# One ScalarE cast and one VectorE difference over 1024 columns in place of two each

### What is the reference?

```python
    base1 = x @ W1.T + b1
    u1 = jnp.einsum('nd,erd->ner', x, A1)
    ...
    for k in range(K):
        oh = jax.nn.one_hot(idx_topk[:, k], E, dtype=x.dtype)
        z1 = (u1 * oh[:, :, None]).reshape(N, E * R)
        h = act(base1 + z1 @ B1_rf * SCALING)
        u2 = jnp.einsum('nf,erf->ner', h, A2)
        z2 = (u2 * oh[:, :, None]).reshape(N, E * R)
        y = h @ W2.T + b2 + z2 @ B2_rf * SCALING
        res = res + w_topk[:, k:k + 1] * y
```

### Which lines change?

The cast of h1 no longer runs by itself between the scaling and the sum. One cast covers both halves of `hid` (1024 columns) once the sum is done, and one difference covers both halves of `gv_l`. The counters fall from two per step to one, and TensorE waits for the one difference.

```diff
             def hi(n, i):
 
-                act.wait_ge(v_d_.sem, v_d_.at(n, i + 1))
                 prior = (n, i - 2) if i >= 2 else (n - 1, i - 2 + NS)
                 if past(prior[0]):
                     act.wait_ge(w2_p.sem, w2_p.at(prior[0], prior[1] + 1))
-                act.activation(gv[0][:, i % 2, 1, :], hid[:, 1, i % 2, :], ACT.Copy).then_inc(hi_a.sem, 1)
                 act.wait_ge(g_d_.sem, g_d_.at(n, i + 1))
-                act.activation(gv[0][:, i % 2, 0, :], hid[:, 0, i % 2, :], ACT.Copy).then_inc(hi_a.sem, 1)
+                act.activation(gv[0][:, i % 2, :, :], hid[:, :, i % 2, :], ACT.Copy).then_inc(hi_a.sem, 1)
...
                 tt(h0, h0, h1, ALU.add).then_inc(g_d_.sem, 1)
-                dve.wait_ge(hi_a.sem, hi_a.at(n, 2 * i + 1))
-                tt(gv[1][:, i % 2, 1, :], h1, gv[0][:, i % 2, 1, :], ALU.subtract).then_inc(lo_d.sem, 1)
-                dve.wait_ge(g_d_.sem, g_d_.at(n, i + 1))
-                dve.wait_ge(hi_a.sem, hi_a.at(n, 2 * i + 2))
-                tt(gv[1][:, i % 2, 0, :], h0, gv[0][:, i % 2, 0, :], ALU.subtract).then_inc(lo_d.sem, 1)
+                dve.wait_ge(hi_a.sem, hi_a.at(n, i + 1))
+                tt(gv[1][:, i % 2, :, :], hid[:, :, i % 2, :], gv[0][:, i % 2, :, :], ALU.subtract).then_inc(lo_d.sem, 1)
...
             def second(n, i):
 
-                pe.wait_ge(lo_d.sem, lo_d.at(n, 2 * i + 1))
+                pe.wait_ge(lo_d.sem, lo_d.at(n, i + 1))
                 for k in range(2):
                     for b in range(2):
                         lora2(i, k, b, 1)
-                pe.wait_ge(lo_d.sem, lo_d.at(n, 2 * i + 2))
```

### Where does the old version spend its time?

One profiled execution on the slowest core, in us unless ns is written; L12 is line 12 of the kernel. 1 busy time (PEld: TensorE's weight loads), 2 busy tenths in 40 slices (PEclk: granted clock), 3 DMA queues, 4 the chain that ended last, 5 costly groups with the idle time before them and its releaser, 6 DMA issues.

```text
span 1349.9 us, 32640 instructions
## 1 busy us (share of the span) xinstructions
PE 1141.5 (85%) x12496; PEld 827.1 (61%) x12496; DVE 1127.6 (84%) x2034; ACT 716.1 (53%) x1354; POOL 520.1 (39%) x343
## 2 busy tenths in 40 slices
PE   2248989799898979989898898979989898998997
PEld 1146657566566756656576665756756575675764
DVE  5688989888898988889888897988889898988844
ACT  4446655365564546556464655636456454755442
POOL 3544352433335342343434325343433524333200
PEclk9999999999998999999899998999989999999998
DMA  7711030202103030120302003030200302010000
GB/s 234 254 68 43 2 126 2 109 16 78 47 0 125 0 109 16 46 79 0 125 0 109 16 8 117 0 113 12 99 25 0 125 0 109 16 64 17 2 17 16
DMA packets 31508, 79.01 MB, mean 59 GB/s; under 512 B 5232, under 2 KB 14064, under 8 KB 28784
## 3 DMA queue, kind: packets, MB, share of 16 engines
q1 hardware_dynamic: 31472, 78.52, 16.0%
HBM read 69.86 MB, written 8.65 MB: 58 GB/s over the span
## 4 chain that ended last, share of the span: by engine, by line
PE 36%; DVE 35%; issue 14%; ACT 10%; POOL 2%; DMA 1%; DVEq 1%; SPq 0%; ACTq 0%; POOLq 0%
PE y L847 15%; PE hid L847 13%; DVE hid L575 4%; DVE hid L573 4%; ACT gv_h L442 3%; PE u_lora L847 3%; PE ring L847 3%; DVE gv_l L580 2%; DVE uv L714 2%; DVE uv L716 2%; ACT hid L420 2%; DVE x L633 2%; DVE uc L761 2%; DVE Ct L592 2%; DVE uc L630 1%
## 5 line engine op out<-in xcount | busy, mean ns | idle before, releaser
L847 PE MATMUL hid<-xT_h,w_h 128*128 128x256 f16 x1024 | 280.3, 274 | 6.0 <-ACT hid L420 4.2
L847 PE MATMUL hid<-xT_l,w_h 128*128 128x256 f16 x1024 | 279.9, 273 | 0.0
L847 PE MATMUL hid<-xT_h,w_l 128*128 128x256 f16 x1024 | 279.8, 273 | 0.0
L420 ACT ACTIVATE hid<-hid,b1s 128x256 f32<-128x256 f32 x512 | 207.1, 474 | 89.3 <-PE hid L847 59.4
L847 PE MATMUL y<-w_h,gv_h 128*128 128x512 f16 x512 | 197.9, 386 | 0.0
L847 PE MATMUL y<-w_l,gv_h 128*128 128x512 f16 x512 | 197.7, 386 | 0.0
L847 PE MATMUL y<-w_h,gv_l 128*128 128x512 f16 x512 | 197.4, 386 | 0.0
L847 PE MATMUL u_lora<-a,gv_h 128*128 128x128 f16 x1024 | 165.1, 223 | 24.9 <-DVE gv_l L580 11.5
L847 PE MATMUL u_lora<-a,gv_l 128*128 128x64 f16 x1024 | 163.5, 195 | 0.0
L440 ACT ACTIVATE gv_h<-hid 128x512 f16<-128x512 f32 x128 | 80.6, 630 | 155.5 <-DVE hid L573 155.5
L400 POOL TENSOR_TENSOR st<-st,mhalf 128x16 f32<-128x16 f32 x32 | 102.5, 3202 | 123.2 <-DVE st L621 123.2
(11 more groups left out here) (191 smaller groups left out, 2875.4 us busy)
## 6 DMA issues: line engine op xcount, KB each, us to landing
decay<-mscr SPq DMA_DIRECT2D x16, 2048.0 KB, 7.3
xin<-in_x SPq DMA_DIRECT2D x16, 512.0 KB, 8.0
kin<-in_ctx_T SPq DMA_DIRECT2D x16, 512.0 KB, 9.0
vin<-in_ctx_tok SPq DMA_DIRECT2D x16, 512.0 KB, 4.8
out<-xoo SPq DMA_DIRECT2D x16, 512.0 KB, 2.8
hid<-in_w1t SPq DMA_DIRECT2D x2, 1024.0 KB, 5.9
xoo<-in_w2t SPq DMA_DIRECT2D x2, 1024.0 KB, 9.3
xoo<-in_w1t SPq DMA_DIRECT2D x1, 1024.0 KB, 9.1
```

Of the source, the lines that this page charges most:

```text
L420: act.activation(hid[:, int(second), i % 2, k * T:(k + 1) * T], H[i % 2][:, k * T:(k + 1) * T], ACT.Gelu_apprx_tanh, bias=b1s[:, 2 * i + k ...
L847: return pe.matmul(out_, l, r, start=start, stop=stop, skip_group_check=True)
```

### How long did it take before?

| | |
|---|---|
| time, median of 3 | 1352.85 us (1350.23 to 1354.53) |
| the profiled execution | 1351.76 us, span 1349.9 us |
| TensorE matmul busy | 1141.5 us, 85% of the span |
| VectorE busy | 1127.6 us, 84%, 2034 instructions |
| ScalarE busy | 716.1 us, 53%, 1354 instructions |
| GpSimd busy | 520.1 us, 39% |
| chain that ended last | PE 36%, DVE 35%, issue 14%, ACT 10% |

### Faster or slower?

The edit cost 7.7% of the run time.

The changed kernel took 1457.16 us (median of 4 runs, 1453.36 to 1459.15) against 1352.48 us before (median of 4 runs, one more than in the table of the kernel before): 1.0774 times as long, 95% interval 1.076 to 1.0788, or 104.7 us more. The profiled execution has a span of 1457.4 us.

A forecast was written before the change was run, and what follows sets the result against it. VectorE and TensorE were both taken as near full. The stall adds 0.99 us per step, 127 us of VectorE's stream; with about a third absorbed some 85 us land, giving 1438 us, range 1395 to 1468.

The forecast's parts named there:

- VectorE is the engine to watch and has little room: Steady part: VectorE busy 695.73 of 800 us, 87%, so little room for a stall; its idle time grows by about 145.
- the change trades start-ups for an overlap: Each step: a start-up saved on ScalarE and VectorE, the casts' overlap lost; stretch 3.86 us, 0.99 longer.
- the stall would lengthen VectorE's stream by 127 us: VectorE idle from the sum until the cast ends: 0.99 us per step over 16 x 8 steps, 127 us.
- the third: Share of the 127 us absorbed by VectorE's existing waits and parts paced by TensorE, so some 85 us land.
- The rival that TensorE sets the end and only the saved start-ups show: Slack hides VectorE's stall; about 0.1 us saved on each of 128 steps, about 1340 us; faster by over 0.3%: 0.04.

### Why the time grew, and what the prediction had right and wrong

The main cause: VectorE works its instructions off in order and was busy for 84% of the span before, and the change makes it stand still about 1.2 us at each of 128 steps, 153.2 us in all, while ScalarE casts 1024 columns. Before, the cast of h1 ran beside the sum and the cast of the sum beside the first difference, and VectorE waited 6.3 us in all. Three runs show it. With the merged instructions kept and only that wait taken away (by subtracting the high parts of the step before) the kernel took 1341.1 us. With no instruction merged and only the cast of h1 held back until after the sum it took 1411.7 us. With the difference left merged and the casts interleaved again it took 1388.5 us. The changed kernel took 1457.2 us and the one before 1352.5. In each of these runs the low parts also come earlier or later to TensorE; but VectorE's named waits for TensorE's results grew by only 10.5 us, so most of the 107.5 us more of span is not TensorE's lateness.

Point by point:

- That VectorE is the engine to watch and has little room: right. Its waits for the casts grew by 146.9 us and its busy time fell by 30.7, 116.2 us net, and the span grew by 107.5. Its idle time was forecast to grow by about 145 us and grew by 138.2.
- That the change trades start-ups for an overlap: right, with the lengths of the instructions near. The cast was put at 1.1 us and took 1.056 (mean), the difference at 1.25 and took 1.255; the stretch of a step was put at 3.86 us and measured 3.81, from 2.87. The saved busy time of VectorE was put at 17 us and was 30.7: 20 us are start-ups (128 times the difference between two medians of 0.692 and one of 1.225), the other 11 fit the long differences, which are shorter now (the longest was 2.379 us before, 1.714 after); why they are shorter is open. Durations flatter the merge, as each reaches into the next instruction: of two differences of 512 columns that don't wait, the second starts 0.61 us after the first, and the instruction behind one of 1024 columns starts after 1.14. That makes an estimated 0.08 us per step, 10 us in all, that VectorE's stream gains by the merge itself.
- That the stall would lengthen VectorE's stream by 127 us, and that about a third of it would be absorbed by waits that VectorE has anyway and by stretches paced by TensorE: the third is the step that failed. 9 of the 116 us net went into VectorE's other idle time, 7%, and these 9 are within the 10.7 us of idle time ahead of the two old differences that went away with them; the rest of its idle time rose from 205.3 to 207.3 us. So nothing is seen to have been absorbed, and 104.7 us landed where 85 were forecast. That the net gain was 116 and not 127 us made up for part of the miss, by luck, as 11 us of it come from the long differences, which the forecast didn't consider. The idea fits a smaller wait: with the cast of h1 held back alone VectorE's busy time and waits for the casts grew by 85.4 us and the span by 61.3; with two casts and one difference by 65.5 and 36.6. The part absorbed was neither a fixed share nor a fixed amount.
- Why less was absorbed in the full change is seen only in part. VectorE's named waits for TensorE's results were 26.2 us before, 28.9 with the cast of h1 held back alone, 21.6 with two casts and one difference, and 36.7 in the changed kernel: TensorE is late itself there. How much of that is its waiting for the later low parts (61.6 us ahead of the second LoRA products, 20.9 before) and how much its lower clock wasn't separated. The clock's mean alone doesn't go with the time: with two casts and one difference four executions had means of 0.931 to 0.970 and took 1385.8 to 1390.6 us, and the one at 0.931 was the shortest.
- The rival that TensorE sets the end and only the saved start-ups show (about 1340 us) was rightly held unlikely: it needed a VectorE that can stall for nothing. The same 1341 us came out once the stall was taken away.

That TensorE now waits for both halves at once is not the cause by itself: with that wait alone changed in the kernel before, the time was 1351.5 us.

The Trainium skill's page "Perfetto Trace Analysis", section "Optimizing Scalar/DVE Operations", says that larger operations can raise throughput if the engine is saturated, and that where ScalarE and VectorE aren't saturated but cause bubbles on other engines, breaking instructions up may let work finish sooner. Both fit the runs: without the wait the merged kernel took 10 us less than the one before, and ScalarE, busy for 48% of the changed kernel's span, held VectorE up with its one long cast, and with that cast broken into two again the kernel took 1388.5 us in place of 1457.2. The page "VectorE: DVE Perf Modes" of the Trainium skill, section "The TRN2 errata — SBUF-src ops pay a fixed extra latency per instruction", has the formula (N + 151) / 0.96 ns for a float32 add of N columns: 691 ns for 512 and, as an estimate by it, 1224 for 1024. The differences here subtract a float16 operand from a float32 one, and their medians, 692 and 1225 ns, agree.

### What carries over to other kernels?

Before two instructions are merged, ask what ran beside each of them: a merged producer hands over only when all of it is done, and an in-order consumer then stands still for its whole length (in the step looked at the cast took 1.06 us, the difference started 0.03 us behind its end, and VectorE had stood idle 1.18 us). Here the start-ups saved on VectorE were worth 20 us of busy time, some 10 us from start to start, and the lost overlap 147 us of waiting. The merge paid, by 10 us, where the consumer read something that was already there; other work put between the cast and the difference might do the same, which wasn't tried. And on an engine as full as this one count a new wait in full: in the runs with smaller waits other idle time gave back some of it, and with the full change none.

### What did the runs show of the hardware?

TensorE's granted clock fell to half after an idle stretch, and low stretches were more frequent in the changed kernel: of its windows of 4 us from 100 us on, 49 of 337 have a granted clock below 0.7, before 17 of 310, and without the wait 20 of 307. Windows of one pair in it (length, busy time of PE, PEld, DVE, ACT, POOL with counts, then the granted clock, DMA share and GB/s):

```profile
708.00:712.00 4.00, 0.00 (x0) 0.00 (x0) 3.96 (x3) 0.00 (x0) 4.00 (x3) 0.84 0.00 0
712.00:716.00 4.00, 3.18 (x16) 1.52 (x18) 2.71 (x6) 1.44 (x2) 0.03 (x1) 0.50 0.00 0
716.00:720.00 4.00, 4.00 (x38) 2.50 (x35) 3.97 (x8) 3.38 (x6) 0.00 (x0) 0.50 0.28 105
720.00:724.00 4.00, 4.00 (x30) 2.57 (x28) 2.35 (x6) 2.84 (x5) 2.48 (x3) 0.88 0.07 26
...
768.00:772.00 4.00, 1.49 (x11) 0.83 (x10) 2.78 (x3) 2.08 (x5) 3.13 (x4) 1.00 0.00 0
772.00:776.00 4.00, 3.51 (x24) 2.62 (x23) 2.78 (x5) 2.76 (x5) 0.00 (x0) 0.52 0.00 0
776.00:780.00 4.00, 4.00 (x22) 1.88 (x20) 2.78 (x4) 1.06 (x1) 0.00 (x0) 0.62 0.00 0
780.00:784.00 4.00, 4.00 (x54) 3.48 (x53) 3.49 (x19) 0.00 (x0) 0.00 (x0) 1.00 0.11 33
```

From 708 to 712 TensorE does nothing, waiting for a chain of VectorE; it then works at 0.50, the lower of its two levels (1.2 of 2.4 GHz), and comes back after 720. One pair of the kernel before, looked at in the same way, has this first stretch too:

```profile
660.00:664.00 4.00, 0.00 (x0) 0.00 (x0) 3.90 (x4) 0.00 (x0) 3.30 (x2) 0.84 0.00 0
664.00:668.00 4.00, 3.90 (x30) 2.21 (x32) 3.59 (x7) 2.63 (x6) 0.00 (x0) 0.50 0.00 0
668.00:672.00 4.00, 4.00 (x30) 2.15 (x25) 3.72 (x9) 3.79 (x5) 0.00 (x0) 0.50 0.35 131
...
716.00:720.00 4.00, 2.50 (x19) 1.46 (x17) 3.07 (x4) 1.83 (x6) 2.90 (x3) 1.00 0.00 0
```

The second stretch, at 0.52 and 0.62 after TensorE was busy 1.49 of 4 us from 768 to 772, has no counterpart there: before, the windows from 708 to 728, which hold the same instructions of VectorE, stay at 1.00, though TensorE is busy only 2.50 of 4 us in one of them. Over the whole run the first of the three products with `W2` took 416 ns in the mean in place of 386. The lower clock follows the stall here and is gone with it: without the wait the mean was 0.962. That it costs much beside the stall isn't shown; what the change adds to VectorE's waits less what it saves in busy time, 116.2 us, already covers the 107.5 us.
